# Slots of the first eight token tiles ahead of the rest, their closing sums between the expert products, and arrays stored by partition

## What was changed

Three things change. The slot tiles are ordered by the half of the tokens: the pairs of the first eight token tiles fill the first 23 slot tiles (16 and at most 7 of padding), the rest of the pairs fill what those leave open and the other 16. Once 23 slot tiles are stored, the rows of token tiles 0 to 7 are gathered, and the sums, squares and normalisation of tiles 0 to 6 run on VectorE and ScalarE between the copies of slot tiles 26 to 38, one token tile for two slot tiles; ScalarE issues the stores of output tiles 0 to 7. Tiles 8 to 15 have buffers of their own, so that their gathers wait for no earlier sum. The ranking has some more small operations on VectorE, and the indices of the gathers are now formed ahead of the expert numbers. The squares go to PSUM.

Second, x, the projection weights, the expert weights, their bf16 copy and the rotary table lie in HBM by partition, so each partition's part of a load is one contiguous run. Third, the global positions are part of the constants, the value weights and the second part of x are issued after the small tables have landed, and VectorE forms the global masks after the first keys and values and not before them.

```diff
+TA = 8
+NSA = 2 * TA + 7
+SUM_AT = {3: 0, 5: 1, 7: 2, 9: 3, 11: 4, 13: 5, 15: 6}
...
-    xfm = dram_in("xfm", [D, L])
+    xfm = dram_in("xfm", [4, 128, 4096])
-    wq_d = dram_in("wq", [D, D])
-    wk_d = dram_in("wk", [D, 256])
-    wv_d = dram_in("wv", [D, 256])
-    wo_d = dram_in("wo", [D, D])
+    wq_d = dram_in("wq", [2, 128, 4096])
+    wk_d = dram_in("wk", [128, 2048])
+    wv_d = dram_in("wv", [128, 2048])
+    wo_d = dram_in("wo", [128, 8192])
-    ew_d = dram_in("ewt", [8, D, D])
+    ew_d = dram_in("ewt", [8, 128, 8192])
-    rope_d = dram_in("rope", [128, 4096], BF16)
+    rope_d = dram_in("rope", [4, 128, 1024], BF16)
-    eb_d = nc.dram_tensor("ewb", [6, D, D], BF16)
+    eb_d = nc.dram_tensor("ewb", [6, 128, 8192], BF16)
...
+    def first_rows(t):
+        if t >= TA:
+            return YG[2 * (t - TA)][:]
+        return AT[:, 1024 * (t - 2):1024 * (t - 1)] if t >= 2 else YP[2 * t][:]
+    def second_rows(t):
+        if t >= TA:
+            return YG[2 * (t - TA) + 1][:]
+        return YP[2 * (t % 2)][:] if t >= 2 else YP[2 * t + 1][:]
+    def sums_of(t):
+        return ZB[t - TA][:] if t >= TA else ZA[t % 3][:]
...
     def gpsimd_program(e):
-        rows_first(WK[:], wk_d[:, :], 256).then_inc(s_wk, 16)
+        e.dma_start(WK[:], wk_d[:, :]).then_inc(s_wk, 16)
         x_chunk(0)
-        rows_first(WV[:], wv_d[:, :], 256).then_inc(s_wv, 16)
+        e.iota(ZR[:, :], [[1, 2048]], base=0, channel_multiplier=0,
+               allow_small_or_imprecise_dtypes=True).then_inc(s_iota, 1)
+        e.wait_ge(s_rope[0], 16)
+        e.wait_ge(s_bvb, 16)
+        e.wait_ge(s_rope[1], 16)
+        e.dma_start(WV[:], wv_d[:, :]).then_inc(s_wv, 16)
         e.dma_start(BRB[:], bv_d[:, :]).then_inc(s_bv, 16)
         x_chunk(1)
-        e.iota(ZR[:, :], [[1, 2048]], base=0, channel_multiplier=0,
-               allow_small_or_imprecise_dtypes=True).then_inc(s_iota, 1)
...
         for a in range(NS):
             gather_rows(a)
+            j = a - NSA
+            if j == 5:
+                e.wait_ge(s_yd[0], 16 * ((NSA + 1) // 2))
+                e.wait_ge(s_yd[1], 16 * (NSA // 2))
+                e.wait_ge(s_eid, 1)
+                gather_results(0)
+                gather_results(1)
+            if j - 4 in SUM_AT:
+                t = SUM_AT[j - 4] + 2
+                e.wait_ge(s_z, t - 1)
+                gather_results(t)
+        for t in range(LAST_BESIDE + 1, TA):
+            e.wait_ge(s_z, t - 1)
+            gather_results(t)
         e.wait_ge(s_y, NS)
-        e.wait_ge(s_yd[0], 16 * (NS // 2 + 1))
+        e.wait_ge(s_yd[0], 16 * ((NS + 1) // 2))
         e.wait_ge(s_yd[1], 16 * (NS // 2))
-        for t in range(NT):
-            if t >= 4:
-                e.wait_ge(s_z, t - 3)
-            for k, dst in ((0, Y1[t % 4]), (1, Y2[t % 4])):
-                ...
+        for t in range(TA, NT):
+            gather_results(t)
...
     def scalar_program(e):
+        for a in range(NS):
+            t = SUM_AT.get(a - NSA)
+            before = SUM_AT.get(a - NSA - 1, 0)
+            if t is not None and t > 0:
+                rstd2(t - 1)
+            results(a)
+            if t is not None:
+                squares2(t)
+                if t > 0:
+                    normalise2(t - 1)
+            elif before > 0:
+                out_rows(before - 1)
+        last = max(SUM_AT.values())
+        out_rows(last - 1)
+        for t in range(last + 1, NT):
+            rstd2(t - 1)
             squares2(t)
             normalise2(t - 1)
+            if t - 1 < TA:
+                out_rows(t - 1)
...
     def vector_program(e):
-        e.wait_ge(s_iota, 1)
-        (the six operations on ZR, GCM and EGM, from here to behind keys_values(0))
...
         keys_values(0)
+        e.wait_ge(s_iota, 1)
+        (the same six operations)
...
+        columns2(0)
+        for a in range(NS):
+            if a + 1 < NS:
+                columns2(a + 1)
+            if a - NSA in SUM_AT:
+                token_sums(SUM_AT[a - NSA])
+        for t in range(max(SUM_AT.values()) + 1, NT):
+            token_sums(t)
```

More of the change, by code:

```diff
@@ L26 @@
 NS = 39
+TA = 8
+NSA = 2 * TA + 7
+SUM_AT = {3: 0, 5: 1, 7: 2, 9: 3, 11: 4, 13: 5, 15: 6}
+LAST_BESIDE = max(SUM_AT[j - 4] + 2 for j in range(NS - NSA) if j - 4 in SUM_AT)
 EWS = 8192
@@ L35 @@
 HEADS = [4 * (2 * (p // 4) + s) + p % 4 for p in range(8) for s in range(2)]
-CF_W = 232
+CF_W = 236
 C_IOTAC, C_BQ, C_BK, C_EPS, C_LC, C_LR, C_RM, C_RI = 0, 16, 24, 26, 27, 43, 47, 63
@@ L272, in build_program @@
     PT = place("PT", [128, 64 * NS], BF16, E7 + 8192 + 2560)
[L273 to L277, removed]
+    YG = [place(f"YG{i}", [128, 1024], BF16, E0 + 2048 * i) for i in range(2 * (NT - TA))]
+    ZB = [place(f"ZB{i}", [128, 1024], F32, E0 + 2 * SLAB + 4096 * i) for i in range(NT - TA)]
     AT0 = top[0]
@@ L299, in build_program @@
     CF = place("CF", [128, CF_W], F32)
+    GPR = CF[:, CF_W - 4:CF_W]
     CB = place("CB", [128, CB_W], BF16)
+    LR0 = top[0]
     LR = [place(f"LR{i}", [128, 512], F32) for i in range(2)]
     KGZ = place("KGZ", [128, 512], BF16)
+    VGZ0 = top[0]
     VGZ = place("VGZ", [80, 2048], BF16)
+    EGM0 = top[0]
     EGM = place("EGM", [80, 2048], BF16)
     GCM = place("GCM", [64, 2048], BF16)
-    MM = place("MM", [128, 136], BF16)
+    assert top[0] == EGM0 + 8192
+    XG = [place(f"XG{i}", [128, 1024], BF16, EGM0 + 2048 * i) for i in range(4)]
+    ZA = [place(f"ZA{i}", [128, 1024], F32, at) for i, at in enumerate((WO0, WO0 + 4096, LR0))]
+    YP = [place(f"YP{i}", [128, 1024], BF16, at) for i, at in enumerate((VGZ0, VGZ0 + 2048, RT0, RT0 + 2048))]
+    MM = place("MM", [128, 144], BF16)
     GWS = place("GWS", [128, 64], BF16)
@@ L385, in build_program @@
     s_yd = [sem(f"expert_rows_stored{i}") for i in range(2)]
-    s_yg = [sem(f"expert_rows_gathered{i}") for i in range(4)]
+    s_yg = [sem(f"expert_rows_gathered{i}") for i in range(NT)]
+    s_z1 = sem("first_choice_added")
     s_z = sem("z_ready")
@@ L390, in build_program @@
     s_o = sem("out_tile_ready")
-    s_out = [sem(f"out_stored{i}") for i in range(4)]
+    s_out = [sem(f"out_stored{i}") for i in range(3)]
+    s_outb = sem("later_out_stored")
     TURN, TURNS = work_turns()
@@ L410, in build_program @@
     mstack.close()
+    qstack = ExitStack()
+    qstack.enter_context(nc.psum_tensor("skip_q", [128, 3072], F32))
+    sq_p = qstack.enter_context(nc.psum_tensor("sq", [128, 1024], F32))
+    qstack.close()
     def bc(v, dims):
@@ L496, in sync_program @@
             e.dma_start(y_d[128 * a:128 * (a + 1), :], YB[a % 2][:]).then_inc(s_yd[a % 2], 16)
-        for t in range(NT):
+        for t in range(TA, NT):
             e.wait_ge(s_o, t + 1)
[L499 to L502, removed]
+            e.dma_start(out_d[128 * t:128 * (t + 1), :], sums_of(t)).then_inc(s_outb, 16)
+        for i in range(3):
+            e.wait_ge(s_out[i], 16 * len(range(i, TA, 3)))
+        e.wait_ge(s_outb, 16 * (NT - TA))
     def gpsimd_program(e):
-        def rows_first(dst, src, n):
-            return e.dma_start(dst.rearrange("p (c n) -> p c n", n=n), src.rearrange("(c p) n -> p c n", p=128))
         def x_chunk(c):
-            rows_first(XB[c][:], xfm[:, 512 * c:512 * (c + 1)], 512).then_inc(s_x[c], 16)
+            e.dma_start(XB[c][:], xfm[c, :, :]).then_inc(s_x[c], 16)
         def expert_load(ex):
-            rows_first(EW[:, EWS * ex:EWS * (ex + 1)], ew_d[ex, :, :], 1024).then_inc(s_ew[ex], 16)
+            e.dma_start(EW[:, EWS * ex:EWS * (ex + 1)], ew_d[ex, :, :]).then_inc(s_ew[ex], 16)
         def expert_convert(ex):
@@ L582, in gather_rows, with gather_results @@
                                  ).then_inc(s_rg[a % 4], 16)
+        def gather_results(t):
+            for n, dst in ((0, first_rows(t)), (1, second_rows(t))):
+                col = R_SI + 16 * n + t
+                e.indirect_dma_start(dst, None, y_d[0:128 * (NS if t >= TA else NSA), :],
+                                     IndirectOffsetOnAxis(ap=RI[:, col:col + 1], axis=0)).then_inc(s_yg[t], 16)
         e.wait_ge(s_x1d, 256)
+        e.wait_ge(s_pv, NSTEP)
         e.wait_ge(s_idx, 1)
@@ L610, in take, with pair_weights @@
             return b
+        def pair_weights(p, ci):
+            j = 4096 * (p // 4) + 512 * ci + 128 * (p % 4)
+            return WQ[:, j:j + 128]
         def keys(qc):
@@ L871, in tensor_program @@
         rk = mp_g[0]
-        e.matmul(rk[:, 0:136], CB[:, B_UPPER:B_UPPER + 128], MM[:, 0:136], start=True, stop=False)
+        e.matmul(rk[:, 0:144], CB[:, B_UPPER:B_UPPER + 128], MM[:, 0:144], start=True, stop=False)
         for t in range(NT):
-            n = 16 - t
+            n = 16 - t + (1 if t < TA else 0)
             i = e.matmul(rk[:, 8 * (t + 1):8 * (t + 1 + n)], CB[:, B_ONES:B_ONES + 128],
@@ L1020, in scalar_program, with results @@
         e.activation(RF[:, R_EX:R_EX + 16], RF[:, R_D:R_D + 16], AF.Exp).then_inc(s_ge, 1)
-        for a in range(NS):
```

(93 more changed lines are left out.)

98 lines of the change are left out of this document (33 added, 65 removed).

## What the kernel has to compute

```python
x = _layernorm(x + attention(x), axis=-1)      # window of 256 to each side, 4 global positions, 16 heads, 4 key groups
x = _layernorm(x + moe(x), axis=-1)

def moe(x):                                    # 2048 tokens of 1024 values per core
    logits = xf @ gate_w.T                     # 8 experts
    w, sel = jax.lax.top_k(logits, 2)
    w = jax.nn.softmax(w, axis=1)
    expert_out = jnp.einsum('nc,edc->ned', xf, expert_w)
    out = sum over the two chosen e of w[n, e] * expert_out[n, e]
    return out

def _layernorm(x, eps=1e-5):
    return (x - mean(x)) / sqrt(var(x) + eps)
```

## The kernel as it stood

| | before |
|---|---|
| median of 3 runs (lowest to highest) | 637.65 us (635.01 to 648.23) |
| the profiled execution: its time, span of its slowest core | 635.3 us, 633.5 us |
| spans of the 8 cores | 621.8 to 633.5 us |
| PE busy | 476.5 us (75%) |
| DVE busy | 368.5 us (58%) |
| ACT busy | 326.6 us (52%) |
| POOL busy | 278.3 us (44%) |
| chain that ended last, by engine | PE 40%, DVE 30%, ACT 12%, DMA 9%, POOL 5% |

### One profiled run, no edit

One profiled execution on the slowest core, in us unless ns is written; L12 is line 12 of the kernel. 1 busy time (PEld: TensorE's weight loads), 2 busy tenths in 40 slices (PEclk: granted clock), 3 DMA queues, 4 the chain that ended last, 5 costly groups with the idle time before them and its releaser, 6 DMA issues.

```text
span 633.5 us, 9085 instructions; the slowest of 8 cores (621.8 to 633.5 us)
## 1 busy us (share of the span) xinstructions
PE 476.5 (75%) x3164; PEld 225.9 (36%) x3164; DVE 368.5 (58%) x781; ACT 326.6 (52%) x467; POOL 278.3 (44%) x273
## 2 busy tenths in 40 slices
PE   0559978887999999998888781499999999960000
PEld 0335543332444444344333341255555555530000
DVE  8527865646799979999566466421111111107885
ACT  0004218886788878887898442012222222224786
POOL 8000205566676767676667610222222222108870
PEclk9979969998999999999999895599999999995555
DMA  8999711672655739173471498534444444317996
GB/s 121 154 180 159 139 67 22 113 131 35 133 83 151 102 99 170 50 117 114 91 210 51 162 332 301 189 124 137 139 133 138 138 136 129 108 66 203 295 303 258
DMA packets 38562, 91.61 MB, mean 145 GB/s; under 512 B 3424, under 2 KB 13028, under 8 KB 38136
## 3 DMA queue, kind: packets, MB, share of 16 engines
q0 software_dynamic: 17840, 44.87, 37.4%
q1 hardware_dynamic: 20680, 46.17, 21.5%
HBM read 94.45 MB, written 35.39 MB: 205 GB/s over the span
## 4 chain that ended last, share of the span: by engine, by line
PE 40%; DVE 30%; ACT 12%; DMA 9%; POOL 5%; issue 4%; POOLq 0%
PE mp L906 21%; DMA XB<-xfm 5%; DVE AT L1250 5%; ACT ES L927 5%; DVE RS L1117 3%; PE pv L665 3%; DVE QP L1119 3%; DVE QP L1114 3%; PE mp_t L889 3%; PE wb L632 3%; DMA YC<-ys,RI 2%; POOL YA L596 2%; ACT LR L938 2%; DVE RS L1113 2%; DVE XP L1258 2%
## 5 line engine op out<-in xcount | busy, mean ns | idle before, releaser
L560 POOL TENSOR_TENSOR ES<-ES,CB 128x256 bf16<-128x256 bf16 (+1 forms) x160 | 145.6, 924 | 157.4 <-ACT ES L927 98.1
L927 ACT ACTIVATE ES<-sp 128x1024 bf16<-128x1024 f32 (+2 forms) x160 | 143.5, 957 | 34.6 <-PE sp L651 34.6
L906 PE MATMUL mp<-EW,XGT 128*128 x624 | 141.8, 381 | 0.1
L1025 ACT CAST YB<-mp 128x1024 bf16<-128x1024 f32 x39 | 39.5, 1014 | 138.9 <-PE mp L906 138.9
L1450 DVE COPY XGT<-mp_t 128x1024 bf16<-128x1024 bf16 x39 | 27.0, 692 | 128.5 <-PE mp_t L889 128.5
L580 POOL DMA_INDIRECT XG<-x1s,RI x39 | 37.0, 949 | 140.7 <-PE mp_t L889 102.3
L665 PE MATMUL pv<-ES,VB 128*128 128x512 bf16 (+2 forms) x448 | 85.8, 309 | 14.4 <-DVE AT L1250 14.4
L906 PEld LDWEIGHTS mp<-EW,XGT 128*128 128x128 bf16 x624 | 59.7, 98 | 65.7 <-issue 1.6
L632 PE MATMUL wb<-XB,WQ 128*128 128x512 bf16 x256 | 59.7, 380 | 6.1 <-DVE XT L1293 2.4
L1250 DVE TENSOR_TENSOR AT<-pv,LR 64x512 bf16<-64x512 f32 x64 | 43.8, 685 | 31.9 <-ACT LR L941 30.8
L651 PE MATMUL sp<-QP,KB 64*128 64x512 bf16 (+2 forms) x448 | 54.6, 311 | 1.3 <-ACT ES L927 1.3
(11 more groups left out here) (180 smaller groups left out, 616.5 us busy)
## 6 DMA issues: line engine op xcount, KB each, us to landing
ewb<-ewt POOLq DMA_DIRECT2D x6, 2048.0 KB, 18.0
EW<-ewb SPq DMA_DIRECT2D x6, 2048.0 KB, 15.0
ys<-YB SPq DMA_DIRECT2D x39, 256.0 KB, 2.1
XR<-xstd SPq DMA_DIRECT2D x16, 512.0 KB, 4.4
out<-SC SPq DMA_DIRECT2D x16, 512.0 KB, 6.1
XB<-xfm POOLq DMA_DIRECT2D x4, 1024.0 KB, 37.7
x1s<-AT SPq DMA_DIRECT2D x16, 256.0 KB, 6.4
EW<-ewt POOLq DMA_DIRECT2D x2, 2048.0 KB, 17.8
```

The source lines that it names most:

```text
L560: e.tensor_tensor(v, v, m, ALU.mult).then_inc(s_mask, 1)
L906: i = e.matmul(mp[a % 2][:, 512 * half:512 * (half + 1)], XGT[a % 2][:, 128 * ci:128 * (ci + 1)], EW[:, DynSlice(v + (1024 * ci + 512 * ha ...
L927: e.activation(dst, src, AF.Exp).then_inc(s_sr[n % 2], 1)
L1025: e.copy(YB[a % 2][:], mp[a % 2][:]).then_inc(s_yr, 1)
```

## On the chip

The edit saved 3.5% of the run time.

The kernel is 3.5% faster: 613.41 us in the median of 4 runs (612.07 to 616.04) against 636.75 us (635.01 to 648.23), ratio 0.9649 with a 95% interval of 0.9621 to 0.9677. The prediction was 604 us with a range of 590 to 618; the time is inside, and 9 us above the likeliest case. Ratios and their intervals leave disturbed executions out, while medians and ranges hold them, and in one experiment (the last) too few executions were undisturbed for a ratio.

What follows compares the result with a forecast made beforehand. The change touches two stretches not limited by TensorE: loading x at the start, gathers and stores at the end. Minus 9 and minus 26, with 2 us of TensorE waits and 1 us of ranking added, sum to minus 32: 604 us, between 590 and 618.

Steps and rivals of the forecast that it cites:

- The close: Behind the last product: eight tiles' gathers and about nine tiles' stores left, 8.7 MB or 35 us, 69 to 43 us, minus 26.
- The start: Loading x before the attention: second part of x some 9 us earlier, queries and attention shifting as much, minus 9.
- Contiguous runs: Loads at the start: transfers rise from 153 to about 200 GB/s, second part of x some 9 us earlier.
- fit into VectorE's idle time: At the start: masks formed later fit VectorE's idle time, so queries and attention shift as much as x, some 9 us.
- The waits of TensorE in the products: Beside the products: transfers rise from 118 to about 250 GB/s, YB stores and gathers land later, 2 us of TensorE waits.
- The ranking: The longer ranking was allowed 1 us.
- The strongest way to no gain: Sums queue ahead of copies feeding TensorE; late gathers hold seven token tiles 3.9 us each, 27 us back, about 632 us.

Runs made afterwards that it cites:

- the last: Kernel before with arrays by partition, positions among the constants, value weights and second part of x issued after the small tables; executions 629.72 and 632.48 us, no ratio.

## Review

### Why the prediction was right, and 9 us too low

The main cause of the outcome is the closing stage: eight token tiles are left behind the last product instead of sixteen, and this stretch went from 69.8 to 44.5 us in the mean of the cores. With the sums moved beside the products and everything at the start as before, the kernel had a ratio of 0.973 (0.965 to 0.981) and a stretch of 44.0 us; with the new layout, order of loads and place of the masks alone it had 0.997 (0.990 to 1.004) and 70.2 us. Direction and main mechanism were as forecast. The forecast of 604 us is the kernel before less a sum of 32 (by its median of 637.65 us that would be 606). Term by term:

- **The close, forecast at -26 us (69 to 43), measured -25.3.** The size was right, the reason in part. It was worked out as 35 us of transfers at 245 GB/s, for 8.7 MB (its own eight tiles of gathers and nine of stores make 8.9). Behind the last product core 2 moved 10.2 MB at 233 GB/s, since eleven output stores are issued there and not nine; by the forecast's own way that would be 42 + 3 + 5 = 50 us. Once the first gathers have landed, the chain of waits of core 2 goes through VectorE and not through a transfer:

```profile
575.32 5.64 DMA YG<-ys,RI
...
586.26 1.20 DVE ZB L1558 x2
587.54 1.17 DVE ZB L1552
588.75 0.15 DVE RF L1337
588.94 0.16 DVE RF L1339
589.14 0.16 DVE RF L1341
589.29 1.21 DVE ZB L1558 x2
```

  A token tile takes 589.29 - 586.26 = 3.03 us of VectorE. The stretch of this core is 13.4 us until the sums run (567.8 to 581.2), 23.3 us of sums (to 604.5), 4.2 us of the last squares and normalisation (to 608.7) and 3.1 us of the last store: 44.0 us. The gathers run ahead of the sums here, each in a buffer of its own. Core 2 does not stand for all. On cores 0, 1, 5 and 7 one of the last sums waits for a gather that lands at 592.8 to 600.4 us, and the chain goes back from there through GpSimd (core 0):

```profile
566.47 0.95 POOL YG L614
...
586.98 0.97 POOL YG L614
...
588.26 8.07 DMA YG<-ys,RI
...
598.09 1.22 DVE ZB L1558 x2
```

  There GpSimd takes 21.8 us to issue the sixteen gathers one after another (566.47 to 588.26), the last one takes 8.07 us, and 10.3 us of sum, squares, normalisation and store follow. So the close is held by VectorE's sums on some cores and by GpSimd's gathers on others, and on both it is as long (44.0 us on core 2 and on core 0, from the end of the last matmul). That the forecast's 43 us, by the rate of the transfers, comes out so near is in good part chance.

- **The start, forecast at -9 us, measured -2.9. This is the step that failed.** (Up to 1.5 us of the -2.9 can be noise; with the start's part alone it was -2.0.) It had two parts. "Contiguous runs" were to raise 153 GB/s to about 200 and bring everything forward by 9 us. With the layout alone the first exponential of the attention came 6.0 us earlier, the attention ended 5.6 us earlier and the ratio was 0.989 (0.983 to 0.995): the mechanism was right and a third smaller. On one core the mean rate of the first 60 us went from 155 to 174 GB/s, with packets of 3.8 KB instead of 0.9. The second part, that the masks formed later "fit into VectorE's idle time", was wrong. They are five dependent operations of 6.9 us in an in-order queue, between the first keys and the second; TensorE, which needs the PSUM that VectorE reads behind them, waited 4.43 us at once (core 2, with the layout and the late masks). Moved late by themselves, on top of the layout, they put the first exponential from 46.2 to 51.3 us and the ratio to 0.998 (0.995 to 1.001). Before, they were formed from 12.9 to 20.5 us on core 7, while the first part of x, which came at 21.4, was still under way: that was the idle time. Holding back the value weights and the second part of x, with the new order of the small tables, costs as well: 2.4 us of the first exponential by itself, and the transfers stand nearly still for 2.5 us (6 GB/s on core 2). With both it is 4.3 us.

- **The waits of TensorE in the products, forecast at +2 us, measured +5.8.** The forecast saw the busy shares of VectorE and ScalarE (they do fit: only on core 1 does TensorE wait for VectorE's copy, 1.4 us) and the rise of the transfers from 118 to about 250 GB/s (187 and 225 measured). It undersized what that rise does to the store of a product, from 2.1 us to as much as 13.15. With the two buffers (YB) that products are stored from, a store may take about two products, 7.8 us less 1 us of copy; one beyond that stops TensorE. With the stores of output tiles 0 to 4 left out, and with them VectorE's wait for these stores, the products took 153.2 us instead of 157.9. So they bring in most of the loss; whether by their traffic or by that wait is not shown. And the forecast put TensorE's clock at nothing: the waits are 3.4 us in the mean of the cores, and on five cores the matmuls behind the longest of them ran slower, on core 6 at granted clocks of 0.60 and 0.71, so that 28 of them took 8.85 us where 16 take 3.45 at the full clock.

- **The ranking, forecast at +1 us, measured +0.9** to the first gather, and +0.4 from there to the first product.

- **The strongest way to no gain** had late gathers hold seven token tiles by 3.9 us each, 27 us in all. It is the right kind of loss at a fifth of the size, and the queue that carries most of it is another: the stores of the products, and mainly on one core a gather.

The sum of what was measured is -2.9 + 0.9 + 0.4 + 5.8 - 25.3 = -21.1 us, against -32: 6 us are missing at the start and 4 in the products.

The Trainium skill's page "DMA: Bandwidth & Descriptors", section "Specifications", gives 512 B as the least size of a transfer for line rate. Taken by itself, that would make the packets of before, 0.9 KB in the mean, large enough and the layout worth nothing. The trace disagrees: the layout alone, with 3.8 KB in the mean, moved 174 GB/s instead of 155 over the first 60 us of a core and had a ratio of 0.989 (0.983 to 0.995), and the measurement decides.

### What to carry to other kernels

Work that waits for a whole stage can begin when half of it is done, if the order of the stage is arranged for that; what it gives is half of the stretch behind it, and what it costs is to be looked for in the latency of the transfers that feed the bound engine, not in the busy shares of the engines that take it over. Here two buffers that were enough at 2 us a store were what stopped first at 7 and more, and TensorE paid twice, by the wait and by the lower clock behind it. And work that is moved "into idle time" is moved in an in-order queue: ask what stands behind it there (here the reading of the PSUM that TensorE needs), and whether the idle time of before (here, waiting for the first load) isn't the better place.

An estimate from the runs: the change without its third part, the sums with the layout but with masks and issues as before, should gain some 3 us more (the layout alone ends the attention 3.6 us before the layout with the new order and the late masks, 343.9 against 347.5). That was not run. In the close, half of the cores are held by GpSimd's issue of sixteen gathers, 1.36 us each, and the others by VectorE's sums, 3.03 us a tile, so a faster VectorE alone would help only some of them.

### What the runs showed of the hardware

A store of 256 KB that lands in 2.1 us beside 118 GB/s stood in the chain with 6.85 to 13.15 us on a core that moved 195 GB/s from 535 to 567 us, far from in proportion. With five stores of 512 KB left out the products took 153.2 us instead of 157.9, and another core moved 187 GB/s from 535 to 556 us while its TensorE was busy for 21.00 of the 21 us. So the rate alone does not tell when the stores come late. The busy share of the DMA engines tells more here: 0.82 in the first stretch and 0.67 in the second, and on the first core 1.02, 1.10 and 0.97 from 535 to 550 us, with 185, 218 and 62 GB/s moved.

TensorE ran slower behind a wait of some us: on the core that stood idle for 3.96 us the granted clock was 0.60 and 0.71 in the 10 us around and behind the wait, against 1.00 in the 30 us before, and 28 matmuls took 8.85 us. On a core whose longest wait was 1.35 us, 32 of them took 7.08 us.

The length of a contiguous run matters between 0.9 and 3.8 KB of mean packet, in loads that convert float32 to bfloat16 on the way: 155 against 174 GB/s over the first 60 us, 8464 against 1463 packets in the software queue (0.9 against 5.8 KB in the mean there), with 92.3% against 83.8% of the engines' time in it for 7.39 and 8.54 MB. Per byte that is 0.923 / 7.39 to 0.838 / 8.54, or 21% less time of the engines.
